# First FFN of a gated two-layer network: sixteen pairs written out in place of a loop of eight, run twice

## The diff under test

On VectorE, GpSimd, ScalarE and TensorE the hardware loop is replaced by a Python loop over the 16 pairs, so that each pair has its own instructions, with constants in place of registers in addresses and semaphore values. Each piece of work ahead is written only if its pair exists. GpSimd's loop then ends with pair 15 (12 instructions instead of 16). For the last pair TensorE waits, in place of the first product of the next pair, until VectorE's additions to x of pair 14 are done.

```diff
--- before.py
+++ after.py
@@ -909,20 +909,22 @@
                 attended(0, 0)
                 transposed(1, 1)
                 norms.normalised(dve, 2, 0)
-                with dve.Fori(0, 2) as m:
-                    for e in range(E):
-                        g, w = m * E + e, 1 - e % 2
+                for g in range(PAIRS):
+                    w = 1 - g % 2
+                    if g + 1 < PAIRS:
                         attended(g + 1, w)
+                    if g + 2 < PAIRS:
                         transposed(g + 2, 1 - w)
+                    if g + 3 < PAIRS:
                         norms.normalised(dve, g + 3, w)
+                    if g + 4 < PAIRS:
                         norms.statistics(dve, g + 4, 1 - w)
-                        add_to_x(g)
+                    add_to_x(g)
 
             @block.gpsimd
             def _(pool):
-                with pool.Fori(0, 2) as m:
-                    for e in range(E):
-                        norms.deviations(pool, m * E + e + 4, e % 2)
+                for g in range(4, PAIRS):
+                    norms.deviations(pool, g, g % 2)
 
             @block.scalar
             def _(act):
@@ -938,14 +940,14 @@
                             .then_inc(hid_ready, 1)
 
                 hidden(0, 0)
-                with act.Fori(0, 2) as m:
-                    for e in range(E):
-                        g = m * E + e
-                        act.wait_ge(eo_done, g + 1)
-                        nc.scalar.activation(eoT[:, :], eo_bank[:, 0:2 * P], ACT.Identity, bias=k.b2[:, e:e + 1]).then_inc(eo_ready, 1)
-                        act.wait_ge(next_done, g + 1)
-                        nc.scalar.activation(outT[:, :], next_bank[:, 0:2 * P], ACT.Gelu, bias=k.ffn_cols[:, 3:4]).then_inc(outT_ready, 1)
-                        hidden(g + 1, (e + 1) % E)
+                for g in range(PAIRS):
+                    e = g % E
+                    act.wait_ge(eo_done, g + 1)
+                    nc.scalar.activation(eoT[:, :], eo_bank[:, 0:2 * P], ACT.Identity, bias=k.b2[:, e:e + 1]).then_inc(eo_ready, 1)
+                    act.wait_ge(next_done, g + 1)
+                    nc.scalar.activation(outT[:, :], next_bank[:, 0:2 * P], ACT.Gelu, bias=k.ffn_cols[:, 3:4]).then_inc(outT_ready, 1)
+                    if g + 1 < PAIRS:
+                        hidden(g + 1, (g + 1) % E)
 
             @block.tensor
             def _(pe):
@@ -977,23 +979,27 @@
                 transpose(1, 1)
                 keep_awake(nc, k, eo_bank, 1)
                 first_product(0, 0)
-                with pe.Fori(0, 2) as m:
-                    for e in range(E):
-                        g = m * E + e
-                        for c in range(H0):
-                            pe.wait_ge(hid_ready, H0 * g + c + 1)
-                            last = nc.tensor.matmul(eo_bank[:, 0:2 * P], k.w2[:, e, c, :], hid[:, c, :], start=c == 0, stop=c == H0 - 1)
-                        last.then_inc(eo_done, 1)
+                for g in range(PAIRS):
+                    e = g % E
+                    for c in range(H0):
+                        pe.wait_ge(hid_ready, H0 * g + c + 1)
+                        last = nc.tensor.matmul(eo_bank[:, 0:2 * P], k.w2[:, e, c, :], hid[:, c, :], start=c == 0, stop=c == H0 - 1)
+                    last.then_inc(eo_done, 1)
+                    if g + 1 < PAIRS:
                         attend(g + 1, 1 - e % 2)
+                    if g + 2 < PAIRS:
                         transpose(g + 2, e % 2)
-                        pe.wait_ge(eo_ready, g + 1)
-                        nc.tensor.matmul(next_bank[:, 0:2 * P], k.next_wT[:, :], eoT[:, :], start=True, stop=True).then_inc(next_done, 1)
-                        first_product(g + 1, (e + 1) % E)
-
-                        pe.wait_ge(outT_ready, g + 1)
-                        for u in range(2):
-                            last = nc.tensor.transpose(attn_bank[:, (2 + u) * P:(3 + u) * P], outT[:, u * P:u * P + P], k.ident[:, :])
-                        last.then_inc(back_done, 1)
+                    pe.wait_ge(eo_ready, g + 1)
+                    nc.tensor.matmul(next_bank[:, 0:2 * P], k.next_wT[:, :], eoT[:, :], start=True, stop=True).then_inc(next_done, 1)
+                    if g + 1 < PAIRS:
+                        first_product(g + 1, (g + 1) % E)
+                    else:
+                        pe.wait_ge(x_done, 2 * PAIRS)
+
+                    pe.wait_ge(outT_ready, g + 1)
+                    for u in range(2):
+                        last = nc.tensor.transpose(attn_bank[:, (2 + u) * P:(3 + u) * P], outT[:, u * P:u * P + P], k.ident[:, :])
+                    last.then_inc(back_done, 1)
 
 
 def second_attention(nc, k):
```

## The computation

```python
x = x + tanh(g_xattn[0]) * xattn0(layernorm(x), ctx)
x = x + tanh(g_ffn[0])   * ffn0(layernorm(x))          # the stage of the change
x = x + tanh(g_xattn[1]) * xattn1(layernorm(x), ctx)
x = x + tanh(g_ffn[1])   * ffn1(layernorm(x))

def ffn0(x):                                  # 4096 tokens, d = 128, h = 512, e = 8
    xn = normalise(x) * ln_scale + ln_bias
    x_attn = xn @ attn_w.T + attn_b + x
    xe = x_attn.reshape(2, 8, 256, 128)       # micro batch, expert, tokens, d
    h  = gelu(einsum('mend,edh->menh', xe, w1) + b1)
    eo = einsum('menh,ehd->mend', h, w2) + b2
    return gelu(eo @ next_w.T + next_b)
```

## Where the time went without the edit

| what | value |
|---|---|
| time, median of 3 runs | 801.58 us (800.24 to 802.79) |
| the profiled execution's own time | 803.54 us |
| its span, first to last instruction | 801.8 us |
| mean granted TensorE clock | 0.978 |
| PE, PEld busy share of the span | 96%, 79% |
| DVE, ACT, POOL busy share of the span | 77%, 68%, 58% |
| instructions | 30260 |

### Its profile

The page is one execution under the profiler, slowest core; times in us unless marked ns, Lnnn a source line. Parts: engine busy times, 40 slices in busy tenths (PEclk is TensorE's granted clock), DMA queues, the critical chain, the costliest instruction groups (busy, mean ns, idle before and its releaser), DMA issues. The chain is left out here.

```text
span 801.8 us, 30260 instructions
## 1 busy us (share of the span) xinstructions
PE 767.4 (96%) x10576; PEld 633.5 (79%) x10581; DVE 617.0 (77%) x2395; ACT 547.5 (68%) x1107; POOL 462.7 (58%) x868
## 2 busy tenths in 40 slices
PE   5899999998999989999999999999999999879996
PEld 2688888876888868888888888888888888548885
DVE  5799999998677767788888888888888888634553
ACT  2588888886455558777777777777777777237773
POOL 4455777781122256577676776776767766215554
PEclk8599999999999999999999999999999999999998
DMA  8804999800200000000000000000000000023110
GB/s 250 284 3 140 278 250 240 194 2 4 72 1 0 0 1 3 2 8 7 7 0 7 7 7 7 0 7 7 7 7 0 7 7 8 8 62 98 39 33 19
DMA packets 56321, 41.69 MB, mean 52 GB/s; under 512 B 3930, under 2 KB 51812, under 8 KB 56017
## 3 DMA queue, kind: packets, MB, share of 16 engines
q1 hardware_dynamic: 52416, 36.32, 17.3%
q0 software_dynamic: 2272, 4.27, 1.6%
q10 hardware_dynamic: 1584, 0.47, 0.4%
HBM read 18.07 MB, written 23.44 MB: 52 GB/s over the span
## 5 line engine op out<-in xcount | busy, mean ns | idle before, releaser
L1685 PE MATMUL l_pv<-l_Z,l_probs 128*128 128x129 f32 x1024 | 164.3, 284 | 3.0 <-ACT l_probs L1513 1.4
L1685 PEld LDWEIGHTS l_pv<-l_Z,l_probs 128*128 128x128 f32 x1024 | 138.3, 191 | 22.9 <-issue 5.2
L1446 POOL TENSOR_TENSOR l_qk_lo<-w,l_qk_hi 128x512 f16<-128x512 f32 x128 | 144.4, 1159 | 1.9 <-ACT l_qk_hi L1527 1.3
L1169 DVE SCALAR_TENSOR_TENSOR x_sb<-l_pv,l_inv,x_sb 128x128 f32 (+1 forms) x256 | 89.7, 351 | 33.7 <-DVE l_inv L1156 6.5
L1513 ACT ACTIVATE l_probs<-l_b 128x512 f32<-128x512 f32 x128 | 72.7, 595 | 56.2 <-PE l_b L1651 56.2
L52 PE MATMUL l_tz<-M,cT 128*128 128x512 f16 x384 | 104.8, 382 | 0.5 <-ACT l_Z L1518 0.3
L1503 ACT ACTIVATE w<-l_qk_bank 128x512 f32<-128x512 f32 x124 | 74.0, 597 | 42.0 <-PE l_qk_bank L52 40.3
L502 DVE TENSOR_REDUCE n_shared<-fold_bank 128x4 f32<-128x512 f32 x128 | 87.0, 680 | 11.8 <-PE fold_bank L739 9.2
L1146 DVE TENSOR_REDUCE l_neg_max<-l_a 128x4 f32<-128x512 f32 x128 | 83.3, 682 | 3.0 <-PE l_a L1629 2.5
L1507 ACT ACTIVATE l_qk_hi<-w 128x512 f16<-128x512 f32 x124 | 77.4, 624 | 1.0
L1518 ACT ACTIVATE l_Z<-l_tz 128x512 f32<-128x512 f32 x124 | 74.2, 599 | 4.4 <-PE l_tz L52 0.9
(11 more groups left out here) (292 smaller groups left out, 2288.6 us busy)
## 6 DMA issues: line engine op xcount, KB each, us to landing
expert_rows<-empty_row SPq DMA_DIRECT2D x8, 2178.0 KB, 23.9
x_sb<-expert_rows SPq DMA_DIRECT2D x36, 66.0 KB, 2.6
w<-in_L_ffn_w SPq DMA_DIRECT2D x1, 2048.0 KB, 9.5
x_sb<-in_x SPq DMA_DIRECT2D x3, 512.0 KB, 6.8
ctx_sb<-in_ctx SPq DMA_DIRECT2D x3, 512.0 KB, 7.8
w_raw<-in_L_ffn_gate_w SPq DMA_DIRECT2D x1, 1408.0 KB, 10.0
w_raw<-in_L_ffn_up_w SPq DMA_DIRECT2D x1, 1408.0 KB, 11.5
downT<-in_L_ffn_down_w SPq DMA_DIRECT2D x2, 512.0 KB, 4.3
```

The costliest lines, as they stand in the source:

```text
L1169: nc.vector.scalar_tensor_tensor(out=total, in0=O[:, h, 0:P], scalar=inv[:, j:j + 1], in1=total, op0=ALU.mult, op1=ALU.add).then_inc(summe ...
L1446: nc.gpsimd.tensor_tensor(qk_lo[:, w, m, Q * u:Q * u + Q].rearrange("p t n -> p (t n)"), qk[:, u, m, :], qk_hi[:, w, m, Q * u:Q * u + Q].r ...
L1685: last = nc.tensor.matmul(pv_bank[m % 2][:, h * (P + 1):(h + 1) * (P + 1)], probs[:, 2 * m + h, :], Z[:, w, 2 * m + h, :], start=True, sto ...
```

## Measured

Change in run time: -0.31%.

| | before | after |
|---|---|---|
| median of 10 runs | 802.40 us (800.24 to 804.27) | 799.64 us (798.35 to 801.03) |
| ratio | | 0.9969, 95% interval 0.9955 to 0.9983 |
| profiled execution: time, span | 803.54, 801.8 us | 800.55, 798.8 us |
| mean granted clock | 0.978 | 0.983 |
| instructions | 30260 | 29881 |

The ratio is a gain of 2.5 us, with an interval of 1.4 to 3.6 us (0.0017 and 0.0045 of 802.4). Ratios here are estimates from all runs and differ a little from the quotient of the medians. The forecast was 799.0 us.

The account below looks back on a forecast made before the run. The prediction took TensorE to bound the kernel around the change. From 801.6 us it took 2.3 us for the stage's end, giving 799.3, and allowed 0.3 us for the clock: 799.0 us, range 797.5 to 800.8.

Parts of the forecast that it names:

- Writing the pairs out buys nothing inside the stage: Inside the stage: TensorE's matmuls already follow without a gap, so unrolling the pairs saves nothing.
- The end of the stage gets 2.3 us shorter: End of the stage: without work for pairs 16 to 19, TensorE starts the next stage at 286.2, not 288.46.
- GpSimd's power is the last thing on the end: End of the stage: the power for pair 19 finishes last, 286.89 to 287.90; TensorE starts the next stage 0.56 us later.
- Inside the stage nothing changes its pace: Inside the stage: TensorE binds and other engines wait for it, so only the stage's end can move.
- 0.3 us for the clock behind the gap: Behind the stage's end: the stretch at granted clock 0.50 may shrink or begin earlier, in idle time; 0.3 us allowed.
- Stalls in the supply of instructions: All sixteen pairs: longer straight code stalls TensorE 0.3 us each, adding 4.8 us, ending at 804.1 us; slower given 0.07.
- the main term: End of the stage: dropping work for pairs that do not exist shortens the last chain, 2.3 us saved.

## Looking back

### Why the prediction was right, and where its terms were off

The main cause of the gain is the end of the first FFN's block, which every engine has to reach. The loop also worked for pairs 16 to 19. In the kernel before, the last work to end was GpSimd's power for pair 19; without the extra work it is the last pair's own addition to x. From the last pair's second product to the first instruction of the next stage took 7.42 us before and 5.36 us after, 2.06 us less. In all, the kernel went from 802.40 to 799.64 us, ratio 0.9969 (0.9955 to 0.9983), a gain of 2.5 us; 799.0 was forecast, with a range of 797.5 to 800.8.

- *Writing the pairs out buys nothing inside the stage.* Right. With all sixteen pairs written out and all the extra work kept the ratio was 1.001 (0.9996 to 1.0024). The loop's turn was free before, too: the second products of pairs 7, 8 and 9 in the timeline of the kernel before start 5.02 and 4.98 us apart, and the turn lies between pairs 7 and 8 (counted from 0).

```profile
240.88 1.89 PE L985 MATMUL f_bank<-f_hid,w 128*128 128x256 f32 x8
...
245.90 1.89 PE L985 MATMUL f_bank<-f_hid,w 128*128 128x256 f32 x8
...
250.88 1.89 PE L985 MATMUL f_bank<-f_hid,w 128*128 128x256 f32 x8
```

The Trainium skill ("Runtime: NRT & Kernel Launch", section "Instruction fetch mechanics") says that a taken branch to a target outside the pages of instructions already held breaks the sequential prefetch and stalls the engine, as one reason for unrolling. The trace shows no such stall on TensorE at this turn.

- *The end of the stage gets 2.3 us shorter.* Right in mechanism, 0.24 us too much (2.06 measured). The forecast took the second Gelu to start 0.63 us after the next product; it starts 0.74 after (283.59 to 284.33), since that product takes 0.70 instead of 0.60 us; and the transposes start 0.15 us behind the Gelu's end (284.80 to 284.95), where next to nothing was allowed. (The work that goes away on TensorE is four first products; the forecast says eight, which is the number of their matmuls in the profile, two for each.)

- *GpSimd's power is the last thing on the end.* Right for the kernel before, but it was only the last link. With the normalisation ahead (VectorE's statistics and normalisations, GpSimd's powers) alone left out, the end was 1.10 us shorter. With only the products, transposes and Gelus ahead and VectorE's work on their results left out and the power kept, it was the whole 2.05 us shorter, because VectorE reached the statistics earlier and the power, from 281.80 to 282.81, ended before the last addition to x, which ended at 283.40.

- *Inside the stage nothing changes its pace.* The forecast put this at nothing, and it missed. Pair 14, the last but one, takes 5.37 us instead of 5.02. VectorE takes up the attention product for pair 15 1.05 us after it starts instead of 0.70. The 0.35 us are in every kernel whose VectorE program lacks the statistics and normalisations of the pairs that do not exist (5.37, 5.38, 5.38, 5.37), and in none that keeps them (5.02 each time). They belong to the kernel, not to an execution. The likely cause, not shown by a run of its own, is VectorE's supply of instructions: in all four traces with the late start a packet on an instruction queue follows it by 0.63 to 0.65 us, and in the four without it the packet comes about 6 us ahead of that instruction (two traces) or not at all (two). That VectorE had been idle does not explain it: the product of the pair before was taken up after 0.70 us, behind 1.62 us of idle time.

- *0.3 us for the clock behind the gap.* Too small for one execution, and wrongly tied to the gap. Where the granted clock fell to 0.50, half speed (1.2 GHz), the next stage's first score product came 7.3 us after ScalarE's first instruction behind the block, otherwise 5.9: a fall costs 1.4 us. Two traces of one and the same kernel, the changed one, show both values. It fell in one profile of the kernel before and in one of two of the changed kernel, and not in the written-out kernel with the same long gap. Filling the idle end of the kernel before with dummy matmuls gained 1.0 us (ratio 0.9988, 0.9977 to 0.9999), as if it met the fall in a good part of its executions, though the interval goes from 0.1 to 1.8 us. Whether the changed kernel meets it less often stays open: filled, it took 799.61 us, unfilled beside it 800.03, within the scatter of both. The Trainium skill ("TensorE: Matmul & The Clock Gate", section "What's actually happening") calls the slow stretch at a kernel's start "run-variable": the same kernel counts a different number of slow matmuls from run to run. Behind this block it varies likewise: the two profiles of the changed kernel have 1.00 and 0.50 behind it.

- *Stalls in the supply of instructions, 0.3 us on TensorE in each pair, 4.8 us in all.* Not on TensorE and not in each pair: 5.02 us a pair in the written-out kernels too. The one late start of 0.35 us on VectorE may be a small case of it.

The sum of what is fixed is 2.06 less 0.35, 1.7 us; measured over the whole stage, from its first second product to the table load, it is 82.63 us before and 81.00 after, 1.63 us less. (The kernel with everything kept but written out takes 82.63 as well.) The two measurements of the change give 2.5 (1.4 to 3.6) and 2.1 us (1.0 to 3.2). What lies above 1.7 may be clock falls or scatter; the runs don't tell. So the mechanism of the main term was right, but that the total came so close, 2.6 forecast and 2.5 measured, is in part luck: the end was put 0.24 us too short and the late start at nothing, and a gain that is not accounted for made up for both. The products ahead left out alone gained 3.8 us (2.5 to 5.1, ratio 0.9953), though its stage is only 1.97 us shorter (80.66 against 82.63). That time is of six runs. Its trace met no clock fall either ahead of the stage or behind it, where the trace of the kernel before met both (1.2 and 1.4 us); how often its executions do is not known. A pair of profiles would have misled here: the changed kernel's span is 3.0 us shorter than before, and its next stage's first score product comes 3.3 us sooner, but 1.4 us of that is a clock fall that one execution had and the other had not.

### What to carry to other kernels

Work for items that do not exist costs nothing while an engine waits anyway, but at a barrier between stages it is on the path of all engines: follow each engine's last instruction before the barrier, and ask what held it, since the engine that ends last may only be the last link. Removing a part that is off the path can also be worth nothing: with the normalisation ahead kept, the end of the stage was as short as without it. The shortest stage of all was even that of the kernel that kept the useless normalisation (80.66 us against 81.00), since pair 14 kept its pace there. Split a difference of two profiles by landmarks in each stage, and check the granted clock in each piece, before it is put down to the edit.

### What was not expected of the hardware

- The clock fall behind a block's end is a matter of the execution: the same changed kernel ran at 1.00 behind it once and at 0.50 or 0.51 from 287 to 290 us another time, and a kernel with all work kept stayed at 1.00 behind the long gap. At the entry of the block it fell in three of eight traces and cost 1.1 to 1.2 us there.
- One instruction of VectorE that waits for TensorE started 1.05 us after the matmul's start in the four traces in which VectorE's program had become shorter, and 0.70 in the four others. A packet on an instruction queue follows it by 0.63 to 0.65 us each time. That the two belong together is likely and not shown.
- The two matmuls of a 128x256 product took 0.70 us together where TensorE had been idle just before, and 0.60 in the steady run.
